# Row, index and gate-slab loads at the head of the load queue's six filling turns, with the other engines' filling turns in a new order

### Which function is being tuned?

```python
def layer(x, ctx, indices):
    # cross-attention, 16 heads of 16, 64 picked context rows for each token
    q = (layernorm(x) @ W_q.T)
    c_kv = ctx @ W_kv_down.T
    kv = c_kv[indices] @ W_kv_up.T                 # k, v
    x = x + softmax(q k / 4) v @ W_out.T
    # feed-forward: gated linear attention, 8 heads of 64, chunks of 64
    y = layernorm(x)
    q1, k1, v = y @ Wq / 8, y @ Wk, y @ Wv
    q2, k2 = y @ Wqa @ Wqb / 8, softmax(y @ Wka @ Wkb)
    gk1 = log_sigmoid(y @ Wg1a @ Wg1b + bg1) / 16
    gk2 = log_sigmoid(y @ Wg2a @ Wg2b + bg2) / 16
    o = gla(q1, k1, v, gk1) + sum over experts e of gla(q2 f_e, k2 f_e, v, gk2 m_e)
    g = y @ Wga @ Wgb
    return x + (o * rsqrt(mean(o * o) + eps) * norm_w * g * sigmoid(g)) @ Wo
```

### What does the change do?

In each of SP's filling turns the load of the index tile IDX moves from behind the query slabs to the head, right behind XA. In turn 3 (c == 0) the load of the slabs ZW moves there too, from behind the store of the other batches' keys. The orders of PE, DVE, ACT and POOL in turns 0 to 5 are rearranged throughout; what is computed stays. Turns 6 to 36 keep their orders; one semaphore there is split (s_d_exp2 gives its second half to s_d_en2) and some are set at another instruction.

```diff
@@ sp_first_tiles
             sp.dma_start(XA[:, :], x[rows(l), :]).then_inc(s_l_load_xa, 16)
+            sp.dma_start(IDX[:, :], idx[rows(l), :]).then_inc(s_l_load_idx, 16)
+            if l == 0:
+                sp_first()
+            if c == 0:
+                sp_w_slabs()
             if d >= 0:
...
             if c == 0:
                 sp_k_store_rest()
-            sp.dma_start(IDX[:, :], idx[rows(l), :]).then_inc(s_l_load_idx, 16)
-            if l == 0:
-                sp_first()
-            if c == 0:
-                sp_w_slabs()
@@ pool_first_tiles
+            if a >= 0:
+                pool.wait_ge(s_a_qparts, 2 * a + 2)
+                pool.tensor_tensor(QPARTS[:, 2, :, :], QREST[:, :, :], QPARTS[:, 1, :, :], ALU.subtract).then_inc(s_a_qrest, 1)
+            pool.wait_ge(s_l_load_idx, 16 * l + 16)
+            pool.tensor_copy(IW[1][:, :], IDX[:, :]).then_inc(s_a_index, 1)
...
+            if b == 0:
+                pool_crest_rest()
+            if c == 0:
+                pool_k_rest()
...
             if b == 0:
                 pool_w_parts()
-            if l == 0:
-                pool_ones()
...
-            pool.wait_ge(s_l_load_idx, 16 * l + 16)
-            pool.tensor_copy(IW[1][:, :], IDX[:, :]).then_inc(s_a_index, 1)
...
             if a == 0:
                 pool_rest_first()
+                pool_frames()
@@ dve_first_tiles
-            if a >= 0:
-                dve.wait_ge(s_a_rstd, 2 * a + 2)
-                dve.tensor_scalar(XN[:, :], XA[:, :], MV[:, 0:1], RSTD[:, 1:2], ALU.subtract, ALU.mult).then_inc(s_a_xn, 1)
...
             if a >= 0:
                 dve.wait_ge(s_a_index, 5 * a + 5)
                 dve.scalar_tensor_tensor(IW[4][:, :], IW[2][:, :], float(2 * BASES), IW[3][:, :], ALU.is_ge, ALU.add).then_inc(s_a_index_dve, 1)
+                dve.wait_ge(s_a_rstd, 2 * a + 2)
+                dve.tensor_scalar(XN[:, :], XA[:, :], MV[:, 0:1], RSTD[:, 1:2], ALU.subtract, ALU.mult).then_inc(s_a_xn, 1)
@@ pe_first_tiles
-            if c >= 0:
-                if c == 0:
-                    pe.wait_ge(s_zw, 16 * len(W_RUNS))
-                pe.wait_ge(s_c_zslabs, 48 * c + 48)
-                z_features().then_inc(s_c_z0_ps, 1)
             if d >= 0:
                 pe.wait_ge(s_d_tokens, 2 * d + 2)
                 pe.wait_ge(s_d_at2, d + 1)
                 kv_products(VM[d % 2])
+            if c >= 0:
+                if c == 0:
+                    pe.wait_ge(s_zw, 16 * len(W_RUNS))
+                pe.wait_ge(s_c_v, c + 1)
+                pe.wait_ge(s_c_zslabs, 48 * c + 48)
+                z_features().then_inc(s_c_z0_ps, 1)
```

More of the change, by code:

```diff
@@ L327, in program @@
         s_d_g2_ps = sem("d_g2_ps")
+        s_d_en2 = sem("d_en2")
         s_d_exp2 = sem("d_exp2")
@@ L892, in pe_first_tiles @@
                 scores(b, 1).then_inc(s_b_scores, 1)
+            if c >= 0:
+                pe.wait_ge(s_a_xt, c + 3)
+                pe.wait_ge(s_c_xm, c + 1)
+                transposes(C0, XM[:, :], KD).then_inc(s_c_xmt_ps, 1)
             if a >= 0:
@@ L899, in pe_first_tiles @@
                 q_product().then_inc(s_a_q_ps, 1)
+            if d >= 0:
+                pe.wait_ge(s_c_sigm, d + 1)
+                pe.wait_ge(s_d_q1, d + 1)
+                gate_products(LS3[d % 2], CUME[d % 2]).then_inc(s_d_g2_ps, 1)
+            if b >= 0:
+                if b == 0:
+                    pe.wait_ge(s_vall, 1)
+                exp_transposes(EXPS[:, 0]).then_inc(s_b_exps_ps, 1)
             if c >= 0:
@@ L907, in pe_first_tiles @@
                 pe.wait_ge(s_d_k1, d + 1)
+                pe.wait_ge(s_d_exp2, 2 * d + 2)
                 half_pairs(MIDD, WQKB, HQ[d % 2], HQ[d % 2]).then_inc(s_d_q2_ps, 1)
             if b >= 0:
-                if b == 0:
-                    pe.wait_ge(s_vall, 1)
-                exp_transposes(EXPS[:, 0]).then_inc(s_b_exps_ps, 1)
+                pe.wait_ge(s_b_exps0_1, b + 1)
+                scores(b, 2).then_inc(s_b_scores, 1)
+                pe.wait_ge(s_b_probs, 2 * b + 1)
+                exp_transposes(EXPS[:, 1]).then_inc(s_b_exps_ps, 1)
+            if d >= 0:
+                pe.wait_ge(s_d_q2, d + 1)
+                inner(KG1T, Q1).then_inc(s_d_a1_ps, 1)
+            if c == 0:
+                pe_v_rest()
             if d >= 0:
@@ L950, in pe_first_tiles @@
                 transposes(D0, flat(KG2T[:, :, :]), NP).then_inc(s_d_k2gt_ps, 1)
-            if b == 0:
-                pe_k_rest()
             if b >= 0:
-                pe.wait_ge(s_b_probs, 2 * b + 2)
-                pe.wait_ge(s_b_exps2_3, b + 1)
-                exp_transposes(EXPS[:, 1]).then_inc(s_b_exps_ps, 1)
+                pe.wait_ge(s_b_exps0_2, b + 1)
+                scores(b, 3).then_inc(s_b_scores, 1)
+            if a == 0:
+                pe_c_first()
+            if c >= 0:
+                pe.wait_ge(s_c_hidden, 3 * c + 3)
+                v_product(XMT[c % 2]).then_inc(s_c_v_ps, 1)
             if a == 0:
                 pe_k_first()
-            if c >= 0:
-                if c == 0:
-                    pe.wait_ge(s_zw, 16 * len(W_RUNS))
-                pe.wait_ge(s_c_zslabs, 48 * c + 48)
-                z_features().then_inc(s_c_z0_ps, 1)
+            if b >= 0:
+                pe.wait_ge(s_b_ot, 2 * b + 1)
+                exp_transposes(EXPS[:, 0]).then_inc(s_b_exps_ps, 1)
             if d >= 0:
@@ L967, in pe_first_tiles @@
                 kv_products(VM[d % 2])
+            if c >= 0:
+                if c == 0:
[3 more added lines that the diff above has]
+                z_features().then_inc(s_c_z0_ps, 1)
+            if b == 0:
+                pe_k_rest()
+            if b >= 0:
+                pe.wait_ge(s_b_exps0_3, b + 1)
+                pe.wait_ge(s_b_probs, 2 * b + 2)
+                exp_transposes(EXPS[:, 1]).then_inc(s_b_exps_ps, 1)
+            if a == 0:
+                pe_v_first()
+            if d >= 0:
                 pe.wait_ge(s_d_at, d + 1)
@@ L1013, in pe_first_tiles @@
                 transposes(TA, ON[:, :], KD).then_inc(s_b_ont_ps, 1)
+            if a >= 0:
+                if a == 0:
+                    pe.wait_ge(s_tables, 1)
+                    pe.wait_ge(s_pads, 1)
+                    pe.wait_ge(s_kt, 3)
+                if a % TPB == 0:
+                    pe.wait_ge(s_batch[a // TPB % 2], batch_loaded(a // TPB))
+                pe.wait_ge(s_a_qslabs, 48 * a + 48)
+                scores(a, 0).then_inc(s_b_scores, 1)
             if d >= 0:
@@ L1274, in dve_first_tiles @@
                 maxima(b, MAXS[:, 0, :]).then_inc(s_b_max, 1)
+            if d >= 0:
+                dve.wait_ge(s_d_scan0, d + 1)
+                dve.tensor_tensor_scan(GSUM[:, HD // 2 + 1:HD + 1], RESET[:, :], LS3[d % 2][:, 0, HD // 2:HD], 0.0, ALU.mult, ALU.subtract).then_inc(s_d_scan1, 1)
+            if e >= 0:
+                dve.wait_ge(s_e_y_ps, e + 1)
+                dve.tensor_tensor(OUT[:, :], MID, X1B[e % 2][:, :], ALU.add).then_inc(s_e_out, 1)
+            if a >= 0:
+                dve.wait_ge(s_a_index_dve, a + 1)
+                dve.scalar_tensor_tensor(IW[5][:, :], IW[2][:, :], float(3 * BASES), IW[4][:, :], ALU.is_ge, ALU.add).then_inc(s_a_weights, 1)
+            if d >= 0:
+                dve.wait_ge(s_c_silu, 4 * d + 1)
+                dve.tensor_reduce(KS[:, 0, :].rearrange("p (a h) -> p a h", a=2), k2_heads, AX.X, ALU.max).then_inc(s_c_soft, 1)
             if c >= 0:
@@ L1305, in dve_first_tiles @@
                 dve.tensor_tensor(HOT[:, :, :], BASE[:, :].unsqueeze(1).to_broadcast([P, BASES, PICKS]), BASETAB[:, :, :], ALU.is_equal).then_inc(s_a_hot, 1)
-            if a == 0:
-                dve_ct_first()
-                dve_k_first()
+            if c >= 0:
+                dve.wait_ge(s_c_rstd, 2 * c + 2)
+                dve.tensor_scalar(XM[:, :], X1[c % 2][:, :], MV2[:, 0:1], RSTD2[:, 1:2], ALU.subtract, ALU.mult).then_inc(s_c_xm, 1)
+            if d >= 0:
+                dve.wait_ge(s_d_q1_ps, d + 1)
+                dve.scalar_tensor_tensor(flat(Q1[:, :, :]), D1, DK ** -0.5, EP[:, :], ALU.mult, ALU.mult).then_inc(s_d_q1, 1)
             if b >= 0:
@@ L1327, in dve_first_tiles @@
                 dve.tensor_copy(PT[0][:, :], ROWS).then_inc(s_b_probs, 1)
+            if d >= 0:
+                dve.wait_ge(s_c_soft, 6 * d + 3)
+                dve.reciprocal(KS[:, 2, :], KS[:, 1, :]).then_inc(s_c_soft, 1)
+            if a == 0:
+                dve_ct_first()
+            if d >= 0:
+                dve.wait_ge(s_c_soft, 6 * d + 4)
+                dve.tensor_scalar(KS[:, 3, :], KS[:, 2, :], RT[:, 3:4], None, ALU.mult).then_inc(s_c_soft, 1)
+                dve.wait_ge(s_d_q2_ps, d + 1)
+                dve.scalar_tensor_tensor(two_halves(flat(QG2[:, :, :])), MIDD, DK ** -0.5, two_halves(EP[:, :]), ALU.mult, ALU.mult).then_inc(s_d_q2, 1)
+            dve.wait_ge(s_l_load_xa, 16 * l + 16)
+            dve.bn_stats(STATS[:, :], XA[:, :]).then_inc(s_a_ln, 1)
+            if d >= 0:
```

(111 more changed lines are left out.)

345 lines of the change are left out of this document (106 added, 239 removed).

### What does the profiler show before the change?

The page is one execution under the profiler, slowest core; times in us unless marked ns, Lnnn a source line. Parts: engine busy times, 40 slices in busy tenths (PEclk is TensorE's granted clock), DMA queues, the critical chain, the costliest instruction groups (busy, mean ns, idle before and its releaser), DMA issues.

```text
span 1126.4 us, 30810 instructions
## 1 busy us (share of the span) xinstructions
PE 1056.5 (94%) x11840; PEld 876.9 (78%) x11840; DVE 981.4 (87%) x2793; ACT 906.1 (80%) x2258; POOL 682.0 (61%) x707
## 2 busy tenths in 40 slices
PE   2559999999999999999999999999999999999985
PEld 1337878888888888888888888888888888888864
DVE  5647999999999999999999999999999999998653
ACT  2447888888888888888888888888888888888862
POOL 4344576766566667665566676665666766556553
PEclk9977999999999999999999999999999999999999
DMA  4431122222222222222212223222222222112111
GB/s 145 144 125 31 49 74 65 74 71 74 55 52 57 65 67 76 75 51 75 60 53 65 61 74 76 61 51 57 77 63 62 69 68 57 46 45 58 37 32 24
DMA packets 86857, 73.82 MB, mean 66 GB/s; under 512 B 34554, under 2 KB 71744, under 8 KB 86711
## 3 DMA queue, kind: packets, MB, share of 16 engines
q1 hardware_dynamic: 86278, 70.98, 23.9%
q10 hardware_dynamic: 432, 0.89, 0.2%
HBM read 37.43 MB, written 13.94 MB: 46 GB/s over the span
## 4 chain that ended last, share of the span: by engine, by line
PE 79%; DVE 8%; DMA 4%; POOL 3%; ACT 3%; SPq 2%; issue 1%; DVEq 0%
PE F L405 9%; PE TM L730 6%; PE F L866 5%; PE F L814 5%; PE F L877 5%; PE F L399 5%; PE F L841 5%; PE F L782 4%; PE F L797 3%; PE F L871 3%; PE F L755 3%; PE F L1104 3%; PE SA L718 3%; PE F L858 3%; PE F L701 3%; PE F L825 3%
## 5 line engine op out<-in xcount | busy, mean ns | idle before, releaser
L725 DVE CUSTOM_DVE_ANT_0 SA<-SA,LNC 128x154 f32<-128x154 f32 x512 | 146.2, 345 | 9.8 <-PE SA L718 8.4
L2136 POOL COPY X1B<-X 128x256 f32<-128x256 f32 x27 | 13.9, 516 | 148.4 <-DVE X L1426 148.4
L730 PEld LDWEIGHTS TM<-CONST,EXPS 128*128 128x128 f32 x512 | 74.1, 207 | 29.6 <-issue 29.0
L730 PE MATMUL TM<-CONST,EXPS 128*128 128x128 f32 x512 | 89.2, 297 | 4.6 <-ACT EXPS L1751 4.6
L711 DVE TENSOR_REDUCE PACKED<-HOT 128x19 int32<-128x1216 bf16 x64 | 92.4, 1443 | 0.0
L725 DVE DVE_READ_ACCUMULATOR2_ANT MAXS<- 128x1 f32 x512 | 70.4, 138 | 0.0
L2131 POOL TENSOR_TENSOR LS<-LS,ZABS 128x1024 f32<-128x1024 f32 x27 | 63.9, 2366 | 4.1 <-ACT ZABS L1894 4.1
L877 PE MATMUL F<-WO,OG 128*128 128x256 f32 x256 | 63.6, 391 | 2.2 <-DVE OG L1516 2.0
L405 PEld LDWEIGHTS F<-XMT,WQ 128*128 128x128 f32 x512 | 63.7, 196 | 1.8
L866 PE MATMUL F<-QM,STATE 128*64 128x128 f32 x1024 | 63.0, 276 | 1.9 <-POOL QM L2197 1.7
L2160 POOL TENSOR_TENSOR QM<-QD,ISEXPT 128x1024 f32<-128x1024 f32 x27 | 64.2, 2378 | 0.6 <-DMA QD<-QG 0.5
(11 more groups left out here) (535 smaller groups left out, 3837.9 us busy)
## 6 DMA issues: line engine op xcount, KB each, us to landing
QD<-QG SPq DMA_DIRECT2D x128, 128.0 KB, 2.4
QS<-q_dram SPq DMA_DIRECT2D x64, 192.0 KB, 3.1
q_dram<-QPARTS SPq DMA_DIRECT2D x32, 192.0 KB, 2.1
XA<-x_dram SPq DMA_DIRECT2D x32, 128.0 KB, 2.1
QS<-q_dram SPq DMA_DIRECT2D x32, 128.0 KB, 3.1
XB<-x_dram SPq DMA_DIRECT2D x32, 128.0 KB, 2.8
out_dram<-OUT SPq DMA_DIRECT2D x32, 128.0 KB, 1.7
EG<-EGP SPq DMA_DIRECT2D x128, 4.0 KB, 1.8
```

The costliest lines, as they stand in the source:

```text
L725: last = dve.tensor_tensor_reduce(s, s, LNC[t % 2][:, :], -1.0, LARGE, ALU.add, ALU.min, out[:, h:h + 1])
L730: pe.transpose(TA[:, cols(hh)], exps[:, 0:P, hh], ident)
```

### How fast was the old version?

| what | value |
|---|---|
| time, median of 3 (lowest, highest) | 1129.9 us (1128.51, 1130.88) |
| profiled execution: its time, its span | 1127.78 us, 1126.4 us |
| busy PE, DVE, ACT, POOL | 94%, 87%, 80%, 61% of the span |
| PE busy in 0 to 100 us | 52.1 of 100 us |
| PE busy in 100 to 300 us | 187.2 of 200 us |

### What was expected?

Filling turns were taken as bound by a chain of waits through transfers, full turns by PE. Index tile 6 us plus ZW 7 to 9 gave 13 to 15 us, less 1 for stores: 1116 us, between 1107 and 1125.

### What happened to the run time?

| | before | after |
|---|---|---|
| time, median (lowest, highest), us | 1129.66 (1128.51, 1130.88) | 1114.22 (1111.85, 1118.49) |
| profiled execution: time, span, us | 1127.78, 1126.4 | 1118.49, 1117.2 |
| gate features' product of turn 3 starts, us | 82.58 | 66.4 |
| turns 3, 4, 5 end, us | 100.34, 134.20, 168.50 | 84.13, 118.91, 152.64 |

A forecast was written before the change was run, and what follows sets the result against it.

The forecast's parts named there:

- The index tile, put at 6 us: Turn 2: index tile loaded at the head lets DVE's maxima begin near 47 to 48 instead of 53.91 us, 6 us.
- ZW at the head of turn 3, put at 7 to 9 us: Turn 3: ZW lands long before its reader, so the gate products start some 7 to 9 us sooner, besides the index tile's 6.
- the first link: Turn 2: the late index tile load, 6.59 us, on which POOL's index work and DVE's maxima hang; worth 6 us.
- 1 us taken off for the setup's stores: Turn 4 waits for the setup's key and value stores, which hardly come sooner than their sources; 1 us against the gain.
- The clock of 80 to 100 us: Granted clock in 80 to 100 us, 0.55, may rise with less idle PE ahead of it; left out of the sum.
- The feared loss through POOL's new order: POOL's key and weight parts, 7 and 6 us, ahead of index work and XN cost the gain: 1134 us; slower 0.06.
- PE's new joint waits: Turns 4 and 5: part of the same slower case, these waits cost what was won, 1134 us; chance of slower 0.06.
- Whatever the fill saves shifts the end by as much: Full turns, about 31 us each and bound by PE, keep their order, so the fill's saving reaches the kernel's end whole.

### Why was the prediction right, and where its sum was off?

The forecast was 1116 us with a range of 1107 to 1125; it came to 1114.22 us, ratio 0.9872 [0.9847, 0.9897].

**The main cause.** Two loads stood in SP's order behind work that they don't need, and each was a link of the chain that leads to the end of turn 3. The whole change brought the end of turn 5 forward by 15.86 us, from 168.50 to 152.64 us. With both loads at the head of the turn and every other engine in its old order the kernel took 1118.8 us and turn 5 ended 11.45 us sooner. The other 4.4 us come from the new orders, and most of them from a few moves in turn 3: with the gate features' product on PE, ACT's first reads of it and ACT's value frames put ahead of the last exponentials' work, beside the two loads, turn 5 ended 14.89 us sooner and the kernel took 1114.05 us, the time of the whole change. Which of these moves carries how much was not run apart.

That the time came so near to the forecast is in part luck. The forecast gave the two loads 13 to 15 us at the end of turn 3 and the new orders nothing; the loads alone brought 11.45 us at the end of turn 5, and the orders another 4.4.

- *The index tile, put at 6 us.* Right: alone it brought turn 5's end forward by 5.82 us and the time to 1122.5 us. In the changed kernel the maxima of turn 2, forecast for 47 to 48 us, began at 46.89 instead of 53.91 us.
- *ZW at the head of turn 3, put at 7 to 9 us behind the first link.* This is the term that was off: the mechanism was right, the size too large. Alone ZW brought 5.36 us at the end of turn 5, and 5.6 us on top of the index tile. With both loads moved the gate features' product, which ZW had released at 82.58 us before, still started at 70.9 us, because it stood behind a wait for ACT's exponentials in PE's old order; in the new orders it starts at 66.4 us. The 16 us by which it moved are thus 5.5 (index tile), 6.1 (ZW) and 4.5 (new orders). I had given part of the third to the loads and named no gain of the orders.
- *1 us taken off for the setup's stores.* Right in kind, small in size: the chain of turn 3 now runs through the value store (8.62 us), DVE waited 1.95 us for it at turn 4's head, and with that wait moved behind the work that doesn't need it turn 3 ended 1.7 us sooner.
- *The clock of 80 to 100 us, left out as possible extra.* It rose from a mean of 0.55 to 1.00. PE had waited 6.5 us for ZW ahead of that stretch before, and 0.3 us ahead of the same product after. How much of the gain is the clock's was not measured by itself, but two traces speak against a large share. With the index tile alone at the head, 16 of turn 3's products behind the gate features still took 2.88 us (3.12 before, 1.78 at the higher level), and turn 5 came 5.82 us sooner all the same. And in a trace whose fill is that of the changed kernel, the last 16 of turn 3 took 3.30 instead of 1.79 us, and turn 5 ended at 153.09, 0.45 us later.
- *The feared loss through POOL's new order.* It did not come, because the index tile is there in time: POOL waited 0.7 us for it in the first 200 us. Nor did PE's new joint waits cost what was won: turns 4 and 5 together took 68.5 us instead of 68.2. The danger is real, though: with the index tile back behind the query slabs the new orders took 1161.7 us, with both loads back 1168.0 us; with the index tile back POOL waited 54.8 us for it in 200 us. The orders and the places of the loads are one change, and the orders alone are 38 us slower than before.
- *"Whatever the fill saves shifts the end by as much."* True for the full turns (898.3 and 898.5 us from turn 5's end to the products of turn 33; PE was busy for 196.4 of the 200 us from 100 to 300 us before, not 187.2 as the table above has it), not for every execution's drain (the last turns, in which the pipeline empties). The profiled one gave back 6.5 us after them, 5.2 of it in products at the lower of the clock's two levels; so its span is only 9.2 us shorter, though turn 5 ended 15.9 us sooner. A second trace of the same kernel lost 2.9 us in these products, and one of the kernel before none. What decides it is not settled: PE idled between 0.5 and 1.2 us right ahead of these products in all three. The kernels with the new orders lost there far more often than those with the old ones, as the last section shows, so a part of what the fill won may be lost through the change itself.

### What carries over to other kernels?

In an in-order queue, ask of each load of the filling stage whether it needs what stands ahead of it; a small load that gates the chain belongs at the head of its turn. When such a load no longer binds, look at once at what stands ahead of its reader in the reader's own order, for that is the next wait. And an order that counts on an early load loses several times the gain when the load is late, so the two are to be tried together and apart.

### What did the runs show of the hardware that was not expected?

The drain has the same instructions in the same order in the kernel before and in the changed one; only some semaphores differ. Its clock was not the same. The state products of turns 34 and 35 took 1.97 us each in the kernel before and in three with the old orders (both loads at the head, the index tile alone, both loads with the moves in turn 3); with ZW alone at the head one of the two took 3.44 us. With the new orders they took 3.27 to 3.68 us in both turns in five of six traces: two of the changed kernel, and one each with ZW, the index tile and both loads put back. Only where DVE's wait for the setup's stores was moved behind the work that doesn't need it were they back at 1.97 us. In all six PE idled 0.89 or 0.90 us ahead of those of turn 34, and 0.30 to 0.66 us with the old orders. So the change may favour the lower clock there; no run had its semaphores apart from its orders. The Trainium skill ("TensorE: Matmul & The Clock Gate", section "What's actually happening") says that the stretch at the lower level differs between runs of one kernel; the 5.2 and 2.9 us lost in two traces of one kernel agree with that. What decides it, and why the two groups differ, was not isolated here.

Where POOL and DVE worked side by side on operands in SBUF, the one that began second was slowed: a DVE sum begun during a POOL product took 2.73 us, and its like with one operand in PSUM 1.22 us; a POOL product begun during that sum took 2.26 us, and 1.28 us without DVE beside it. The POOL product that began first took 2.36 us, as it did alone. With two of POOL's long products of the last turns given to DVE the kernel was 4.6 us faster, where the count of products had promised 7 to 13.
